# Last two attention units in an order of their own, and the second batch's routing logits by halves from fp32 features

## What was changed

The five empty turns of the loop are replaced by an order written out for the last two units, `drain()`, on each engine. Their seven transposed probability tiles use four PSUM banks (`psX` and `psS`) and four SBUF slots (two in `qE`), and the last unit's values go to `psP`. The low part of the last unit's output is made by VectorE, no longer by GpSimd. ScalarE's table load for the square root stands behind the scale of the last unit. The first batch's logits stand ahead of the last output projection. The norm of the second batch is done in two halves of two tiles, and the square sum of the last tile by VectorE. Its logits are multiplied as one fp32 product of the turned features and the unsplit gate weights, into another bank, with no low part. VectorE's choice of the first batch's experts moves behind the features of the second.

The diff, cut to its core (a line of "..." is left-out text):

```diff
-        turned = [psX[0], psX[1], psS[1], psO]
+        turned = [psX[0], psX[1], psS[0], psP]
+        LATE = KT[NU - 2]
+        ALL_PJ = max(ITEM.values())
+
+        def slot_of(kt):
+            return kt % 2 + (2 if kt > LATE and (kt - LATE - 1) % 4 > 1 else 0)
+
+        def slot_before(kt):
+            return None if LATE + 2 < kt <= LATE + 4 else kt - 4 if kt > LATE + 4 else kt - 2
+
+        def turned_probs(kt):
+            return (psX + psS)[slot_of(kt)]
+
+        def probs_high(kt):
+            n = slot_of(kt)
+            return pTh[:, n, :] if n < 2 else qE[:, 0, n - 2, :]
+
+        def probs_low(kt):
+            n = slot_of(kt)
+            return pTl[:, n, :] if n < 2 else qE[:, 0, n, :]
+
+        def out_of(u):
+            return psP if u == NU - 1 else psO
+
+        def whole(t):
+            return second[:, (0, 1, 5, 6)[t - TB], :]
...
-            for u in range(NU + 5):
+            for u in range(NU):
                 step(u)
+            out_low(NU - 4)
+            out_low(NU - 3)
+            spread(NU - 1)
+            out_low(NU - 2)
...
-                wait(pe, v_pl, kt - 2)
+                if slot_before(kt) is not None:
+                    wait(pe, v_pl, slot_before(kt))
+                else:
+                    pe.wait_ge(v_max, QM * NU)
                 for j in range(QM):
-                    last = turn(psX[kt % 2][:, j * P:(j + 1) * P], probs(u, j)[:, k * P:(k + 1) * P], idn[:, :])
+                    last = turn(turned_probs(kt)[:, j * P:(j + 1) * P], probs(u, j)[:, k * P:(k + 1) * P], idn[:, :])
...
-                pe.wait_ge(g_ol, u + 1)
+                if u < NU - 1:
+                    pe.wait_ge(g_ol, u + 1)
+                else:
+                    pe.wait_ge(v_ol, 1)
...
-                wait(act, s_PV, kt - 2)
-                copy(pTh[:, kt % 2, :], psX[kt % 2][:, :]).then_inc(a_ph, 1)
+                if slot_before(kt) is not None:
+                    wait(act, s_PV, slot_before(kt))
+                else:
+                    act.wait_ge(s_S, QM * (NU - TB))
+                copy(probs_high(kt), turned_probs(kt)[:, :]).then_inc(a_ph, 1)
...
+            def logits_whole(t):
+                for k in range(KC):
+                    last = mm(psO[:, t * 2 * NE:t * 2 * NE + NE], whole(t)[:, k * P:(k + 1) * P], graw[:, k, :],
+                              start=(t == TB and k == 0), stop=(k == KC - 1), skip_group_check=True)
+                last.then_inc(s_rt, 1)
...
+            def drain():
+                one, two = NU - 2, NU - 1
+                turn_probs(one, 0)
+                turn_probs(one, 1)
+                values(one - 1, 1)
+                turn_scale(one - 1)
+                turn_probs(one, 2)
+                turn_probs(two, 0)
+                out_project(one - 3)
+                values(one, 0)
+                turn_probs(two, 1)
+                values(one, 1)
+                turn_probs(two, 2)
+                values(one, 2)
+                turn_scale(one)
+                out_project(one - 2)
+                turn_probs(two, 3)
+                values(two, 0)
+                out_project(one - 1)
+                values(two, 1)
+                pe.wait_ge(v_os, two)
+                turn_scale(two)
+                values(two, 2)
+                values(two, 3)
+                out_project(one)
+                pe.wait_ge(v_gate, 1)
+                pe.wait_ge(v_pj, ITEM["f", 9, 0])
+                pe.wait_ge(v_pl, KT[NU - 1] + 1)
+                for t in range(TB):
+                    logits(t)
+                out_project(two)
+
+            drain()
+            pe.wait_ge(v_pl, KT[NU])
+            pe.wait_ge(v_os, NU)
+            for t in (TB, TB + 1):
+                turn_rows(t)
+            for t in (TB, TB + 1):
+                pe.wait_ge(a_hth, t - TB + 1)
+                logits_whole(t)
+            for t in (TB + 2, TB + 3):
+                turn_rows(t)
+            pe.wait_ge(a_hth, 3)
+            logits_whole(TB + 2)
+            pe.wait_ge(v_htl, 1)
+            logits_whole(TB + 3)
...
-                if seg == 4 and r in (2, 4):
-                    for i in range(2):
-                        square(TB + r - 2 + i, (v_ye, 3 * TB + r - 1 + i))
...
-                    if u == NU:
-                        nc.scalar.activation(junk[:, :], ones[:, 0:1], ACT.Sqrt)
...
+            def turned_hi(t):
...
+                copy(whole(t), turned[t - TB][:, 0:D]).then_inc(a_hth, 1)
+
+            def drain():
+                one, two = NU - 2, NU - 1
+                probs_hi(one, 0)
+                scale_of(one - 1)
+                probs_hi(one, 1)
+                out_hi(one - 2)
+                probs_hi(one, 2)
+                probs_hi(two, 0)
+                out_hi(one - 1)
+                probs_hi(two, 1)
+                scale_of(one)
+                probs_hi(two, 2)
+                probs_hi(two, 3)
+                out_hi(one)
+                scale_of(two)
+                nc.scalar.activation(junk[:, :], ones[:, 0:1], ACT.Sqrt)
+                out_hi(two)
+                square(TB, (v_ye, 3 * TB + 1))
+                square(TB + 1, (v_ye, 3 * TB + 2))
+                root(7, 1, slice(TB, TB + 2))
+                act.wait_ge(s_PV, KT[NU])
+                for t in range(2):
+                    features_hi(t)
+                square(TB + 2, (v_ye, 3 * TB + 3))
+                for t in range(2, TB):
+                    features_hi(t)
+                root(8, 1, slice(TB + 2, NT))
+                for t in range(TB, NT - 1):
+                    turned_hi(t)
...
-            at = slice(TB, NT)
-            mean_square(4 * TB, at)
-            parts = psS[0][:, 0:NT * 2 * NE].rearrange("p (t c e) -> p t e c", c=2, e=NE)
+            parts = psS[1][:, 0:NT * 2 * NE].rearrange("p (t c e) -> p t e c", c=2, e=NE)
+            whole_parts = psO[:, 0:NT * 2 * NE].rearrange("p (t c e) -> p t e c", c=2, e=NE)
...
-                link(V.tensor_reduce(logit[:, of, :], parts[:, of], mybir.AxisListType.X, ALU.add))
+                if tiles[0] == 0:
+                    link(V.tensor_reduce(logit[:, of, :], parts[:, of], mybir.AxisListType.X, ALU.add))
+                else:
+                    link(V.tensor_copy(logit[:, of, :], whole_parts[:, of, :, 0]))
...
-            best(range(TB))
-            finish_root(7, at)
-            for t in range(TB, NT):
-                expert_features(t)
-            for t in range(TB, NT):
-                dve.wait_ge(a_hth, t - TB + 1)
-                V.tensor_tensor(hTl[:, :, t * P:(t + 1) * P], turned[t - TB][:, 0:D].rearrange("p (k n) -> p k n", k=KC),
-                                hTh[:, :, t * P:(t + 1) * P], ALU.subtract).then_inc(v_htl, 1)
-            dve.wait_ge(v_htl, TB)
+            def drain():
+                one, two = NU - 2, NU - 1
+                denominator(one)
+                probs_lo(one, 0)
+                scale_out(one - 1)
+                denominator(two)
+                probs_lo(one, 1)
+                probs_lo(one, 2)
+                probs_lo(two, 0)
+                probs_lo(two, 1)
+                scale_out(one)
+                probs_lo(two, 2)
+                probs_lo(two, 3)
+                take_y(3 * TB)
+                take_y(3 * TB + 1)
+                scale_out(two)
+                dve.wait_ge(a_oh, NU)
+                V.tensor_tensor(ol[:, two % 2, :], oS[:, two % 2, :], oh[:, two % 2, :], ALU.subtract).then_inc(v_ol, 1)
+                first, rest = slice(TB, TB + 2), slice(TB + 2, NT)
+                mean_square(4 * TB - 2, first)
+                take_y(3 * TB + 2)
+                take_y(3 * TB + 3)
+                dve.wait_ge(v_ye, 4 * TB)
+                apart(dve)
+                link(V.tensor_tensor_reduce(second[:, 7, :], yN[:, NT - 1, :], yN[:, NT - 1, :], 1.0, 0.0, ALU.mult, ALU.add,
+                                            ssq[:, NT - 1:NT]))
+                finish_root(7, first)
+                expert_features(TB)
+                expert_features(TB + 1)
+                mean_square(4 * TB - 1, rest)
+                finish_root(8, rest)
+                expert_features(TB + 2)
+                expert_features(TB + 3)
+                dve.wait_ge(s_ht, TB)
+                V.tensor_copy(whole(NT - 1), turned[TB - 1][:, 0:D]).then_inc(v_htl, 1)
+                best(range(TB))
+
+            drain()
+            dve.wait_ge(a_hth, 3)
```

More of the change, by code:

```diff
@@ L436, in build @@
         g_ol = sem("g_ol")
+        v_ol = sem("v_ol")
         g_rx = sem("g_rx")
@@ L1119, in values @@
                 if k == 0:
-                    wait(pe, v_os, u)
+                    if u < NU - 1:
+                        wait(pe, v_os, u)
+                    else:
+                        pe.wait_ge(v_pj, ALL_PJ)
                     if u % QUAD < TB:
@@ L1125, in values @@
                 quad, i = divmod(u // TB, 4)
-                pairs = lambda p: p[:, kt % 2, :].rearrange("p (i r q) -> p r i q", r=2, q=P)
```

(28 more changed lines are left out.)

## The program it belongs to

```python
# B=2, T=512, D=256, 32 query heads, 8 KV heads, head dim 64, E=8, F=1024, TOPK=2
h = layernorm(x) * (1 + ca) + sa
x = x + ga * window_attention(h)              # RoPE, sinks, window 128
h = layernorm(x) * (1 + cb) + sb
# ffn(h):
h1 = h + attention(rmsnorm(h, ln1_w))         # causal, 32 heads, @ wo
t  = rmsnorm(h1, ln2_w)
probs = softmax(t @ gate_w); topw, topi = top_k(probs, 2)
topw = topw / sum(topw)
moe = sum over e in topi of topw * ((relu(t @ w1[e]) * (t @ w3[e])) @ w2[e])
x = x + gb * (h1 + moe)
```

## Where the time went without the edit

| | |
|---|---|
| median of 3 runs | 1044.0 us (1042.93 to 1045.59) |
| profiled execution, its own time | 1046.03 us |
| its span | 1044.4 us |
| mean granted TensorE clock | 0.968 |
| busy share: TensorE / VectorE / ScalarE / GpSimd | 91% / 72% / 71% / 45% |
| TensorE busy, 760 to 780 us (last full units) | 19.81 of 20 us, clock 1.00 |
| TensorE busy, 785 to 790 us | 2.67 of 5 us, clock 1.00 |
| TensorE busy, 805 to 825 us (norm, routing) | 8.36 of 20 us, clock 0.50 |
| TensorE busy, 845 to 860 us (experts) | 14.28 of 15 us, clock 1.00 |

### Its profile

How to read it: one execution, slowest core, us unless ns; L and a number is a source line. 1 busy time by engine, 2 the same in 40 slices (tenths; PEclk the granted TensorE clock), 3 DMA queues, 4 the chain that set the end, 5 groups by cost and what they waited for, 6 DMA issues and landing times.

```text
span 1044.4 us, 22635 instructions
## 1 busy us (share of the span) xinstructions
PE 952.0 (91%) x6862; PEld 893.5 (86%) x6862; DVE 747.4 (72%) x2180; ACT 745.4 (71%) x2058; POOL 469.7 (45%) x566
## 2 busy tenths in 40 slices
PE   5669999999889999999999999999997689999991
PEld 3459998999789999988999999999986589999991
DVE  6757887778888777777777777777774766666646
ACT  3258787888788888788888788887885355555541
POOL 4336767869566533433453332222222952222243
PEclk8879999999999999999999999999998699999996
DMA  8779798897466876465557555445302385555313
GB/s 174 190 161 288 220 240 238 228 249 185 122 157 162 219 182 173 121 164 131 136 138 164 131 157 131 119 121 153 82 2 74 127 282 164 170 164 164 104 59 118
DMA packets 146056, 166.15 MB, mean 159 GB/s; under 512 B 79194, under 2 KB 100714, under 8 KB 140816
## 3 DMA queue, kind: packets, MB, share of 16 engines
q1 hardware_dynamic: 129440, 143.58, 53.0%
q0 software_dynamic: 3712, 11.16, 3.3%
q10 hardware_dynamic: 12784, 9.97, 3.1%
HBM read 105.88 MB, written 58.79 MB: 158 GB/s over the span
## 4 chain that ended last, share of the span: by engine, by line
PE 65%; DVE 12%; ACT 9%; issue 8%; DMA 2%; SPq 1%; POOL 1%; DVEq 1%; ACTq 0%; POOLq 0%
PE psO L1131 16%; PE psS L1098 11%; PE psX L1108 10%; PE psY L1147 8%; PE psP L1030 7%; ACT wgt_hi L1364 3%; DVE gated L2111 2%; PE psO L1114 2%; PE psP L1043 2%; PE psP L1060 2%; ACT relu_s L1669 2%; DVE pbuf L1788 2%; DVE pTl L1798 1%; PE psS L1281 1%; PE psX L1281 1%
## 5 line engine op out<-in xcount | busy, mean ns | idle before, releaser
L1407 ACT ACTIVATE pbuf<-pbuf,nmax 128x257 f32<-128x257 f32 (+5 forms) x512 | 264.4, 519 | 41.6 <-DVE nmax L1788 40.5
L1788 DVE CUSTOM_DVE_ANT_0 pbuf<-psS,mcau 128x256 f32<-128x256 f32 (+3 forms) x512 | 221.0, 435 | 77.9 <-PE psS L1098 68.4
L1098 PE MATMUL psS<-kT,qE 128*128 128x256 f32 (+3 forms) x1024 | 235.9, 315 | 16.9 <-DVE nmax L1788 15.8
L1798 DVE TENSOR_TENSOR pTl<-psX,pTh 128x512 fp32r<-128x512 f32 x272 | 186.9, 687 | 76.6 <-ACT pTh L1364 76.0
L1364 ACT ACTIVATE pTh<-psX 128x512 fp32r<-128x512 f32 x272 | 160.7, 591 | 57.9 <-PE psO L1131 40.4
L1131 PE MATMUL psO<-pTh,vpad 128*128 128x256 f32 x1088 | 187.0, 294 | 3.4 <-DVE oS L1804 2.6
L827 POOL TENSOR_TENSOR ol<-oS,oh 128x256 fp32r<-128x256 f32 x128 | 95.1, 743 | 201.4 <-ACT oh L1364 196.9
L1098 PEld LDWEIGHTS psS<-kT,qE 128*128 128x128 f32 x1024 | 160.1, 192 | 27.4 <-DVE nmax L1788 21.5
L1108 PE MATMUL psX<-idn,pbuf 128*128 128x128 f32 x1088 | 162.1, 274 | 7.9 <-DVE pTl L1798 7.8
L1131 PEld LDWEIGHTS psO<-pTh,vpad 128*128 128x128 f32 x1088 | 150.3, 190 | 10.8 <-DVE oS L1804 5.6
L1108 PEld LDWEIGHTS psX<-idn,pbuf 128*128 128x128 f32 x1088 | 126.2, 141 | 14.4 <-DVE pTl L1798 8.3
(11 more groups left out here) (294 smaller groups left out, 2293.2 us busy)
## 6 DMA issues: line engine op xcount, KB each, us to landing
qE<-qd SPq DMA_DIRECT2D x128, 256.0 KB, 6.0
qd<-st SPq DMA_DIRECT2D x24, 1024.0 KB, 4.6
mrawV<-in_w_moe SPq DMA_DIRECT2D x32, 384.0 KB, 3.6
mrawB<-in_w_moe SPq DMA_DIRECT2D x32, 384.0 KB, 3.3
kT<-kd SPq DMA_DIRECT2D x64, 128.0 KB, 4.5
kT<-kd SPq DMA_DIRECT2D x32, 256.0 KB, 4.3
qd<-tmp SPq DMA_DIRECT2D x8, 1024.0 KB, 4.2
kd<-st SPq DMA_DIRECT2D x5, 1024.0 KB, 4.8
```

Source lines behind the costliest of these rows:

```text
L1098: last = mm(psS[j % 2][:, 0:n], qE[:, g % 2, j, t * P:(t + 1) * P], kT[:, g % 2, c, k0:k0 + n], start=(c == 0), stop=(c == 1))
L1407: nc.scalar.activation(pj, src, ACT.Exp, bias=nmax[:, u % 4, j:j + 1], scale=-1.0, accum_out=sums[:, u % 4, j:j + 1]).then_inc(a_exp, 1)
L1788: V.tensor_tensor_reduce(dst, psS[j % 2][:, 0:n], mcau[:, SEQ - n:], -SCALE, 3e38, ALU.add, ALU.min, nmax[:, u % 4, j:j + 1]).then_inc(v_m ...
L1798: V.tensor_tensor(pTl[:, kt % 2, :], psX[kt % 2][:, :], pTh[:, kt % 2, :], ALU.subtract).then_inc(v_pl, 1)
```

## On the chip

New time over old: 0.9958, so close to no change.

The kernel after takes 1039.73 us (median of 19 runs, 1037.17 to 1043.65) against 1045.45 us for the kernel before (median of 19 runs beside it, 1042.17 to 1046.64). The ratio, taken over all runs, is 0.9958, with a 95% interval of 0.9948 to 0.9968. The profiled execution took 1039.4 us, its span is 1037.8 us, and its mean granted clock 0.969.

The account below looks back on a forecast made before the run. Latency was taken to bound a stretch of about 45 us where no engine is full. Features 4.5 us earlier plus 0.5 us of selection gave 5 us, so 1039.0 us, range 1036.3 to 1041.8.

Parts of the forecast that it names:

- Table load: Drain: the 1.28 us load on ScalarE precedes the first probability copy; moved back, with four slots, chain starts about 1.3 us earlier.
- Size of the drain's gain: Last two units: later table load, four slots and the last output projection's filled 1.05 us wait together give 2.5 to 3 us.
- Choice of experts moved and norm by halves: Ahead of the second batch's features: 1.35 us choice leaves VectorE's path, norm half overlaps; with the drain, features 4.5 us earlier.
- GpSimd passes this on: After the last features: GpSimd's 16.2 us of low parts start on them, so its end moves by the same 4.5 us.
- The step that missed is the last: Selection: VectorE's routing gains 4.5 to 5 us, one more selection precedes GpSimd's end, TensorE's 5.49 us shorten by some 0.5.
- The sum: Whole stretch: 4.5 us from earlier features plus 0.5 us from the selection make 5 us; experts behind unchanged.
- The slower case: First expert's pass, some 20 us: clock stays at 0.50, about 10 us lost, about 1049 us; chance of slower 0.04.

Follow-up runs that it names:

- split logits: The whole change, but the second batch's logits again from high and low parts, still by halves: 1039.26 us, ratio 0.9942 to the kernel before.

## Review

### Why the prediction was right, and where a step of it missed

The forecast was 1039.0 us, 5 us below the kernel before as it was on record then (1044.0 us). Measured were 1039.73 us and a ratio of 0.9958 (0.9948 to 0.9968), so a gain of 4.4 us.

**The main cause is the drain: the new order of the last two units, with four slots.** From the last exp to the end of the last output projection it took 17.81 us before and 13.76 after, and TensorE was busy in all of the first 10 us. With the new drain alone, and the norm, the choice of experts and the second batch's logits as before, the stretch from the last exp to the matmuls behind the selection shrank by 4.70 us (45.92 to 41.22) and the kernel's ratio was 0.9943 (0.9927 to 0.9960). With the new order kept but two slots, that drain took 20.35 us and nothing was gained (ratio 1.0014, 0.9998 to 1.0029). So the slots are needed by this order; what they would gain in the old order was not run.

**Table load.** Said: 1.28 us on ScalarE stand on the path. Right: put back in front of the first copy it lengthened the drain from 13.76 to 15.11 us. At the end of the stretch 0.4 us of that was left, and the kernel's time did not differ from the whole change's beyond the noise (ratio 0.9962, 0.9946 to 0.9978).

**Size of the drain's gain.** Said: 2.5 to 3 us with the last projection's wait. Too small: 4.05 us. The prediction counted the load and the last wait (1.05 us), and too little for the waits between copies, subtractions and values that two slots make. What the last projection's filled gap gave by itself was not run. VectorE's wait for ScalarE's copies in the drain was 6.9 us before, 2.0 after, and 11.4 with two slots.

**Choice of experts moved and norm by halves.** Said: the rest of 4.5 us up to the last features, so 1.5 to 2. The size was right: 1.6 us (5.67 to 4.06 us from the last projection to the last features). But 0.6 us of it came already with the new drain alone (5.08 us), where the first batch's logits lie ahead of the last projection and the choice no longer waits for them; the two steps named gave 1.0. Together the features came 5.66 us earlier.

**GpSimd passes this on.** Said: its 16.2 us of low parts begin with the features, and its end moves with them. Right: 16.33 us before, 16.25 after. With three of its six weight pieces cut to 8 columns the selection on TensorE began 4.19 us earlier.

**The step that missed is the last.** Said: one more selection ahead of GpSimd's end, and TensorE's part 0.5 us shorter. It was 1.0 us longer (6.11 to 7.10 us from GpSimd's end to the matmuls behind the selection). VectorE's routing was ready at 811.13 us, 4.6 us ahead of GpSimd's end, but its cast of the slots was let through by neither gap between GpSimd's pieces: 4.60 us for 16 numbers in each of 128 partitions, against 0.80 us before and 0.17 us with GpSimd out of the way. No selection was made before GpSimd's end where one had been, with a second 0.2 us behind it. The prediction took it that one VectorE operation gets in at each gap, which is what the selections did before. With GpSimd made to wait for the cast ahead of its fifth piece, the cast took 0.82 us, that last part 5.92 us, and the stretch 40.44 us in place of 41.17. In the traces of the kernel before and of four variants (the new drain alone, split logits, two slots, the table load first) the cast got in by itself.

A selection more was not to be had even so. It needs the cast to be ready one GpSimd piece (1.8 us) earlier against GpSimd's end, and the cast was issued 4.58 us ahead of that end after the change and 4.38 us before: routing and GpSimd had moved up together. With the table load first, where the cast got in, one selection was through before GpSimd's end, as in the kernel before, and the last part took 6.07 us against 6.11. The lost 1.0 us is in part the clock's too: in the 4 us behind GpSimd's end it was 0.50, 0.50, 0.63 and 1.00 in the kernel before, and 0.50, 0.50, 0.50 and 0.84 after, which by an estimate from these figures is 0.3 us of full clock.

So in the trace of the whole change, halves and fp32 logits add next to nothing to the drain (41.17 against 41.22 us), and the times show no gain from them either. What decides whether the cast gets in is not settled: with the table load first it was issued 1.1 us ahead of the gap, as in the whole change, and got in. How often the kernel after misses the gap can't be read from one trace of it.

**The sum** came out near by two errors that offset each other: 1.2 us too little up to the features, 1.5 us too much behind them. That the time fell so near the forecast is in part luck.

**The slower case** named was TensorE's clock staying at its lower level through the first expert's pass. It did not: the granted clock was back at 1.00 (its upper level) from 820 to 860 us, after 0.50 from 800 to 815.

The Trainium skill ("SBUF — State Buffer", "Who interferes with whom") says that VectorE and GpSimd share one pair of SBUF ports, which an instruction holds to its end while the other engine's blocks, and that cast and tensor_scalar are among the operations that can need the pair. The traces agree: the cast took 0.17 us without GpSimd's pieces and 4.60 us beside them. By the same section the one that issues first gets the pair. At two gaps of this trace it was otherwise: the cast, issued 1.06 us ahead of the first, was passed over, and no run here shows why.

### What to carry to other kernels

When a software pipeline runs empty, its stages no longer hide each other: give the last units more buffers (banks that the stages ahead have left are free) along with an order of their own. Here the order made for four slots was slower than the old loop when it had only two (24.4 against 23.5 us from the last exp to the features); more slots without a new order were not run. Move one-time costs such as a table load behind the last copy that the path needs. Before you count a gain, follow it past the next engine that works back to back: here 1.0 us of earlier features was lost again mostly because a tiny VectorE operation missed its turn against GpSimd. And compare how far each of two chains moves: one gains on the other only by the difference.

### What the hardware showed that was not expected

- A VectorE cast of 128x16 took 0.17 us with GpSimd out of the way, 0.55 to 1.08 us where it got in at the next gap between GpSimd's subtractions of 1.8 us each (five traces), 0.82 us where GpSimd was made to wait for it, and 4.60 us where it was passed over (one trace). The selections of 128x320 took 0.38 us alone and up to 1.93 us beside GpSimd.
- The fp32 logits save TensorE nothing. Two tiles take 8 rows of the trace and 1.87 us at clock 0.50 with 8 columns moving; split, the four tiles took 3.58 us with 16 columns moving, 1.79 us for two, in the kernel before. Each fp32 matmul shows as two. What they save is VectorE's four subtractions, for one copy more.
- TensorE's selection of 32 matmuls took 6.22 us when begun at 816.21 and 7.60 us when begun at 812.02: the clock rose to 1.00 only about 5.9 us after its start in the second case (0.50 up to 817.64, 0.93 over the next 2 us) and about 2.8 us after it in the first (0.65 over the same 2 us). TensorE had been idle for 9.40 us in the first case and 4.97 us in the second, so the longer idle time was not the one that cost more.
- The time from the start to the last exp varied from 780.2 to 784.3 us between single traces of kernels that do the same work up to there, which is nearly as much as the whole gain; only the stretch cut at fixed points, or many runs, shows a change of this size.
